# Decayed attention with its value products two gaps behind its scores, and latent attention with its value and logit products transposed

## The chip, the cores and the metric

The kernel runs on one core of a Trainium2 chip. The time is the device time of one launch in microseconds (us). A launch computes four layers one after the other for a batch of eight sequences of 512 tokens: a softmax attention, a quantized feed-forward layer, a decayed attention and a latent attention whose output a layer of routed experts takes up. The change touches the third layer and the first half of the fourth.

## What is computed

The reference of the two parts, cut to what matters (both run over 8 sequences of 512 tokens; the decayed attention's chunks of 128 tokens are taken in pairs by the kernel, as two chunks of 256):

```python
# decayed ("lightning") attention, 16 query heads, 4 key/value heads, head size 64
scores = einsum('bhtd,bhsd->bhts', qi, ki) * mask          # mask: decay, lower triangle
o = einsum('bhts,bhsd->bhtd', scores, vi) + einsum('bhtd,bhde->bhte', qi * q_dec, kv)
kv = blk_dec * kv + einsum('bhtd,bhte->bhde', ki * k_dec, vi)
x = layernorm(x + out @ Wo.T)
# latent attention, 16 heads, K and V of 8 values a head (LAT = 128), 8 experts
V = hs @ v_w + v_b
attn = softmax(Q[..., :8] @ K.T / sqrt(8)); ao = attn @ V
mla_out = concat([ao, zeros]) @ o_w + o_b
probs = softmax(mla_out @ router_w + router_b)             # E = 8; top 2 of them are used
```

## The kernel before

Each layer is a function that writes out the programs of the five engines itself: PE (TensorE), DVE (VectorE), ACT (ScalarE), POOL (GpSimd) and SP (SyncE, which issues DMAs). The work on a sequence is cut into named steps ("keys"). A table, filled by `put(gap, engine, key)`, says in which gap of a round a step stands on its engine; an engine runs its steps in the order of the gaps, and within a gap in the order that a `sorted` gives. One pass of the loop is one round (one sequence). Keys that are put at a gap below `ROUND` belong to the next sequence ("ahead"). There is no timer: a gap has no length of its own. Every step waits by semaphores for the steps it needs, and an engine that waits holds up everything behind it.

**Decayed attention** (`decay_attention`, names `decay_...`), 24 gaps a round. Its keys, with the line of the instruction:

- PE: `T` transposes the input (L859); `Q`, `KV` project a tile of 128 tokens (six matmuls, L110); `QT`, `KT` transpose the rotated result (L874); `S` scores, two matmuls (L893); `A` value products of a block, two keys q = 0 and 1 (L905, L908); `KV2` the state (L916); `IN` its product with the queries (L924); `W` output projection, two halves a token tile (L933).
- DVE: `ROT` rotates a projection into the buffer `rt` (L979), `VC` copies V (L986), `VD` V times decay (L992), `M` the decay product of a score tile, which makes `pt` out of `ps_s` (L1003), `TM`, `OA`, `LA` the outputs (L1009, L1015, L1019), `XH`, `XL` the two parts of the transposed input (L965, L969), `F`, `B`, `G`, `N` residual and normalization of a token tile (L1026 to L1038).
- ACT: `C` empties `QT` and `KT` (L1067, L1071), `KH` the state (L1076), `HA` the output's high part (L1087).
- POOL: `Y0`, `Y1`, `HI`, `LO` finish a rotated unit (L1111, L1116, L1119), `VV` copies V (L1126), `LA` (L1130), `EPS` and `RSTD` (L1134, L1139).

Numbers behind a name are the unit: `Q.1.3` is the second half of the heads, token tile 3; `KV.0` token tile 0; `S.g.c.n` is head group g, chunk c, tile n. Four rules of the code matter. There is one buffer `rt`, so a `ROT` waits until POOL's `LO` of the unit before it is done. The projections, transposes, `KV2` and `W` share three PSUM banks (`ps_m`) in turn, so each waits until the key three places before it in that list is emptied. `A` with q = 0 waits for `M` n = 1 of its block, q = 1 for n = 2. And POOL's first step on `KV.0` overwrites `kr`, which `KV2.3` of the sequence before still reads:

```python
if c == 0 and u in (("KV", 0), ("KV", 1)):
    hold(pool, *pe_s.at(shift(j, -1), "KV2", KVH - 1))
```

**Latent attention** (`latent_attention`, names `mla_...`), 64 gaps a round, each with a score matmul `S` (L1656) for DVE's maximum `M` (L1796), and a shifted one `ST` (L1668) for ACT's exponential `X` (L1899). After every fourth comes the value product `A` (L1677). Between them stand the rest: `T`, `Y` (the projections that give Q and K), `V`, `TM`, `BT`, `CT`, `MT`, `RL` (the router's logits), `MO`, `POS`. They share two PSUM banks in turn. `ML` is the last DVE step that `RL` needs. `V` and `RL` are each 4 token tiles times six matmuls with the tokens' tile as stationary operand: 24 matmuls of 128 columns for `V`, 24 of 8 columns for `RL`.

Of the kernel before, what the change touches and what calls it, by code (L numbers as in the profile page):

```python
# [34 lines left out]
EPS = 1e-5  # L35
# [597 lines left out]
def decay_attention(nc, const, x_in, x_out, w_q, w_kv, w_o, rope_tab, near_tab, from_tab, to_tab, name):  # L633
# [6 lines left out]
    with ctx:  # L640
        sb = lambda n, s, dt=F32: ctx.enter_context(nc.sbuf_tensor(f"{name}_{n}", s, dt))
        sem = lambda n: ctx.enter_context(nc.semaphore(f"{name}_{n}"))
        ident = const["ident"]
# [64 lines left out]
        put(10, "gpsimd", ("VV", 0)); put(15, "gpsimd", ("VV", 1))  # L708
        for g, at in enumerate((12, 14, 22, 25)):
            put(at, "vector", ("VD", g)); put(at + 1, "tensor", ("KV2", g)); put(at + 1, "scalar", ("KH", g))  # L710
        for b, (g, c) in enumerate(blocks):
            at = S0 + 3 * b
            for n in range(3):
                put(at + n, "tensor", ("S", g, c, n)); put(at + n + 1, "vector", ("M", g, c, n))
            for q in range(2):
                put(at + 3 + q, "tensor", ("A", g, c, q))
            if c == 0:
                put(at + 5, "scalar", ("HA", g, 0)); put(at + 5, "vector", ("LA", g, 0))
            else:
                put(at + 4, "tensor", ("IN", g)); put(at + 5, "vector", ("TM", g), ("OA", g))  # L720
                put(at + 6, "scalar", ("HA", g, 1)); put(at + 6, "gpsimd", ("LA", g, 1))
# [690 lines left out]
E_ = 8  # L1412
# [5 lines left out]
def latent_attention(nc, const, x_in, sorted_out, counts, pieces_in, w, name):  # L1418
# [8 lines left out]
    with ctx:  # L1427
# [12 lines left out]
        vb, orow, rrow = sb("vb", [P, LAT]), sb("orow", [P, D]), sb("rrow", [P, E_])  # L1440
# [80 lines left out]
        put(10, "tensor", ("V",), ahead=True); put(12, "vector", ("VB",), ahead=True)  # L1521
# [7 lines left out]
        put(end + 18, "tensor", ("RL",))  # L1529
# [13 lines left out]
        for eng in ("tensor", "vector", "scalar", "gpsimd"):  # L1543
# [6 lines left out]
        emptied = {"T": (dve_s, "XL"), "Y": (dve_s, "YL"), "V": (dve_s, "VB"), "BT": (dve_s, "AO"), "CT": (dve_s, "CL"),  # L1550
                   "POS": (dve_s, "PT"), "MT": (dve_s, "ML"), "MO": (dve_s, "MO"), "RL": (dve_s, "LG"), "TM": (dve_s, "QM")}
# [12 lines left out]
        with nc.Block() as block:  # L1564

            @block.sync
            def _(sp):
                weights = [(raw_y[:, :, :], w["base"].rearrange("(k p) n -> p k n", p=P)), (raw_v[:, :, :], w["v_w"].rearrange("(k p) n -> p k n", p=P)),
                           (raw_r[:, :, :], w["router_w"].rearrange("(k p) n -> p k n", p=P)), (raw_o[:, 0, :], w["o_w"][0:P, :])]
                small = [(yb[:, :], w["base_b"]), (one_rows[:, :], w["one_rows"]), (vb[:, :], w["v_b"].partition_broadcast(P)),  # L1570
# [144 lines left out]
            def _(dve):  # L1715
# [54 lines left out]
                def steps(i, run):  # L1770
                    for key in run:
# [83 lines left out]
            def _(act):  # L1855
# [12 lines left out]
                def steps(i, run):  # L1868
                    for key in run:
# [7 lines left out]
                        elif kind == "YH":  # L1877
# [4 lines left out]
                            op = nc.scalar.activation(yh[:, n, :], ps_m[:, bank["Y", n], :], ACT.Identity, bias=yb[:, n:n + 1], scale=1.0)  # L1882
                        elif kind == "CH":
# [556 lines left out]
```

## Time and profile before

| what | before |
|---|---|
| median of 3 runs | 3339.65 us (3336.1 to 3341.83) |
| profiled execution, its own time | 3345.92 us |
| span of its trace | 3344.2 us |
| decayed attention in it, first to last PE instruction | 1460.8 to about 2170 us |
| one round of it (five in a row) | 84.1 to 87.1 us |
| latent attention, first transpose to the last POOL step | 2190.3 to about 2962 us |
| one round of it | 92.2 to 92.6 us |
| PE busy | 2795.7 us, 84% of the span |

A round is taken from the first transpose of one sequence to that of the next. Both loops run seven rounds, with the work of the first sequence's start ahead of them and of the last one's end behind them. The profiled execution is 6.3 us above the median; 1.7 us of it lie outside the span.

### The profile page before, as it was taken

How to read it: one execution, taken by the hardware profiler on the slowest of the kernel's cores; microseconds unless marked ns; L12 is line 12 of the kernel's file. 1: busy time of each engine (PE TensorE's matmuls, PEld its weight loads, DVE VectorE, ACT ScalarE, POOL GpSimd, SP SyncE). 2: the span in 40 equal slices, each digit the busy share in tenths (PEclk: the TensorE clock that was granted, in tenths of full speed). 3: DMA queues.
4: the chain of work that ended last, by engine and by line, in shares of the span. 5: the costliest groups of instructions: out<-in, count | busy, mean ns of one | idle time of the engine just before them, and what ended most of it. 6: DMA issues, size and time to landing. Idle time of an engine off the chain costs nothing. (4 is left out here: it accounts for less than half of the span.)

```text
span 3344.2 us, 61178 instructions
## 1 busy us (share of the span) xinstructions
PE 2795.7 (84%) x16250; PEld 1983.8 (59%) x16251; DVE 1982.4 (59%) x3657; ACT 1286.5 (38%) x2719; POOL 1071.8 (32%) x1447
## 2 busy tenths in 40 slices
PE   5998999989899948868888888868888888818992
PEld 4676666666666647756666666634544444417992
DVE  3666656566565657755555555566656666535664
ACT  3555554545555512212221221134444444514443
POOL 4334343343434211135555555400111111121225
PEclk8999999999999979989999999979889888969996
DMA  1101111111101121131111010032222221033225
GB/s 62 39 24 43 40 26 40 29 40 35 31 30 30 33 75 38 38 111 29 30 31 31 27 31 22 24 93 51 63 63 63 63 54 53 25 123 120 72 72 194
DMA packets 146407, 175.46 MB, mean 52 GB/s; under 512 B 21002, under 2 KB 109730, under 8 KB 145570
## 3 DMA queue, kind: packets, MB, share of 16 engines
q1 hardware_dynamic: 135076, 149.96, 15.5%
q0 software_dynamic: 6912, 18.96, 1.5%
q10 hardware_dynamic: 4224, 4.19, 0.4%
q8 instruction: 92, 1.51, 0.2%
q14 instruction: 103, 0.84, 0.1%
HBM read 90.89 MB, written 37.06 MB: 38 GB/s over the span
## 5 line engine op out<-in xcount | busy, mean ns | idle before, releaser
L560 ACT ACTIVATE soft_probs<-soft_ps_s,soft_mx 128x512 f32<-128x512 f32 x512 | 347.4, 684 | 395.6 <-DVE soft_mx L479 370.3
L1796 DVE TENSOR_REDUCE mla_mx<-mla_ps_s 128x1 f32<-128x512 f32 x512 | 333.9, 684 | 241.2 <-PE mla_ps_s L1656 210.0
L479 DVE TENSOR_REDUCE soft_mx<-soft_ps_s 128x1 f32<-128x512 f32 x512 | 329.1, 684 | 237.1 <-PE soft_ps_s L389 224.6
L1899 ACT ACTIVATE mla_pt<-mla_ps_t 128x512 f32<-128x512 f32 x512 | 292.6, 600 | 394.9 <-PE mla_ps_t L1668 361.5
L389 PE MATMUL soft_ps_s<-soft_ks,soft_qs 128*128 128x512 f32 x1024 | 309.1, 421 | 13.6 <-ACT soft_probs L560 13.6
L398 PE MATMUL soft_ps_p<-ident,soft_probs 128*128 128x128 f32 x2048 | 266.5, 273 | 12.5 <-issue 6.2
L398 PEld LDWEIGHTS soft_ps_p<-ident,soft_probs 128*128 128x128 f32 x2048 | 236.6, 141 | 47.1 <-issue 7.5
L389 PEld LDWEIGHTS soft_ps_s<-soft_ks,soft_qs 128*128 128x128 f32 x1024 | 170.6, 189 | 147.6 <-issue 59.1
L489 DVE COPY soft_pt<-soft_ps_p 128x512 f32<-128x512 f32 x256 | 175.3, 685 | 137.5 <-PE soft_ps_p L398 132.7
L1656 PE MATMUL mla_ps_s<-mla_stack,mla_pad 128*128 128x512 f32 x512 | 235.2, 466 | 23.7 <-DVE mla_mx L1796 18.6
L407 PE MATMUL soft_ps_a<-soft_pt,soft_v 128*64 128x512 f32 x1024 | 251.8, 613 | 0.0
L1668 PE MATMUL mla_ps_t<-mla_shifted,mla_pad 128*128 128x512 f32 x512 | 224.5, 440 | 27.4 <-ACT mla_pt L1899 25.0
L979 DVE TENSOR_TENSOR decay_rt<-decay_ps_m,decay_rope 128x1024 f32<-128x1024 f32 (+1 forms) x96 | 100.3, 1044 | 177.5 <-PE decay_ps_m L110 111.0
L1656 PEld LDWEIGHTS mla_ps_s<-mla_stack,mla_pad 128*128 128x128 f32 x512 | 104.6, 205 | 166.9 <-DVE mla_mx L1796 75.5
L567 ACT COPY soft_pt<-soft_ps_p 128x512 f32<-128x512 f32 x256 | 149.7, 585 | 82.0 <-PE soft_ps_p L398 69.0
L1111 POOL TENSOR_TENSOR decay_rt<-decay_rt 128x256 f32<-128x256 f32 (+1 forms) x160 | 114.8, 739 | 175.6 <-DVE decay_rt L979 175.6
L588 POOL TENSOR_TENSOR soft_rt<-soft_rt 128x256 f32<-128x256 f32 (+1 forms) x192 | 120.1, 647 | 133.5 <-DVE soft_rt L466 133.5
L1067 ACT CAST decay_qs<-decay_ps_m 128x512 fp32r<-128x512 f32 x128 | 71.5, 588 | 232.0 <-PE decay_ps_m L874 230.6
L1677 PE MATMUL mla_ps_a<-mla_pt,mla_v 128*32 128x512 f32 x1024 | 154.0, 677 | 7.7 <-ACT mla_pt L1899 5.1
L1668 PEld LDWEIGHTS mla_ps_t<-mla_shifted,mla_pad 128*128 128x128 f32 x512 | 102.3, 201 | 96.0 <-ACT mla_pt L1899 82.6
L2313 POOL DMA_INDIRECT answers<-moe_blank,moe_xt x72 | 69.1, 959 | 227.7 <-DVE moe_blank L2234 227.7
L466 DVE TENSOR_TENSOR soft_rt<-soft_ps_m,soft_rope 128x1024 f32<-128x1024 f32 (+1 forms) x96 | 99.6, 1037 | 70.3 <-POOL soft_st L599 38.9
(350 smaller groups left out, 6737.1 us busy)
## 6 DMA issues: line engine op xcount, KB each, us to landing
soft_rrep<-inverse SPq DMA_DIRECT2D x128, 128.0 KB, 2.9
mla_pad<-mla_stack SPq DMA_DIRECT2D x256, 64.0 KB, 2.0
moe_xt<-by_expert SPq DMA_DIRECT2D x72, 129.0 KB, 2.1
soft_ks<-soft_ks SPq DMA_DIRECT2D x64, 128.0 KB, 2.3
decay_ks<-decay_ks SPq DMA_DIRECT2D x64, 128.0 KB, 2.4
raw<-in_L_ffn_w SPq DMA_DIRECT2D x16, 512.0 KB, 8.5
mla_stack<-mla_yh SPq DMA_DIRECT2D x128, 64.0 KB, 2.1
soft_xc<-in_L_attn_x SPq DMA_DIRECT2D x8, 512.0 KB, 4.2
```

Source lines behind the costliest of these rows:

```text
L389: last = nc.tensor.matmul(ps_s[:, s_bank(n), :], qs[:, h, P * t:P * t + P], ks[:, b, g, :], start=(b == 0), stop=(b == 1))
L398: last = nc.tensor.transpose(ps_p[:, c % 2, P * t:P * t + P], probs[:, h % 2, t, P * c:P * c + P], ident[:, :])
L407: last = nc.tensor.matmul(ps_a[HD * s:HD * s + HD, 0, :], v[:, 1, c, HD * g:HD * g + HD], weights_of(2 * p + s, c), start=(c == 0), stop=( ...
L479: op = vv.tensor_reduce(out=mx[:, h, t:t + 1], in_=ps_s[:, s_bank(4 * h + t), :], axis=AX.X, op=ALU.max, negate=True)
L489: op = vv.tensor_copy(weights_of(h, c), ps_p[:, c % 2, :])
L560: op = nc.scalar.activation(probs[:, h % 2, t, :], ps_s[:, s_bank(4 * h + t), :], ACT.Exp, bias=mx[:, h, t:t + 1], scale=1.0, accum_out=rs ...
L567: op = nc.scalar.copy(weights_of(h, c), ps_p[:, c % 2, :])
L1656: last = nc.tensor.matmul(ps_s[:, (4 * t + s + 16 * a) % S_BANKS, :], pad[:, QUADS + a, s, P * t:P * t + P], stack[:, a, :], start=True, s ...
L1668: last = nc.tensor.matmul(ps_t[:, s % 2, :], pad[:, a, s, P * t:P * t + P], shifted[:, a, :], start=True, stop=True)
L1677: last = nc.tensor.matmul(ps_a[32 * s:32 * s + 32, 0, :], v[:, t, 4 * a + s, :], pt[:, t % 2, s, :], start=(t == 0), stop=(t == TT - 1), t ...
L1796: op = vv.tensor_reduce(out=mx[:, a, t, s:s + 1], in_=ps_s[:, (16 * a + 4 * t + s) % S_BANKS, :], axis=AX.X, op=ALU.max, negate=True)
L1899: op = nc.scalar.activation(pt[:, t % 2, s, :], ps_t[:, s % 2, :], ACT.Exp, scale=KPH ** -0.5)
```

## The change

In the decayed attention the table is changed: both `A` of a block go from gaps `at + 3` and `at + 4` to `at + 5`, and what follows on them (`HA`, `LA`, `IN`, `TM`, `OA`, `LA` on POOL) one gap later; `VD`, `KV2` and `KH` of g = 2 and 3 go two gaps later; the four `W` one or two gaps later, but `EPS`, `RSTD`, `N` and `ST` nearer to them. Within a gap DVE now runs `F` first, then `M`, then the rest; before, `M` stood behind the `ROT` and `VC` of its gap. In the latent attention `V` and `RL` have the weights as stationary operand and all 512 tokens as moving columns: six matmuls each. ACT copies the result (`VA` with the bias added, `RC`), PE turns it back with four transposes (`VT`, `RT`), and DVE takes it from there. `V` goes from gap 10 to gap 8 and `VT` stands in gap 11; `RL` goes from `end + 18` to `end + 17`, and `RT` takes its place.

```diff
-        put(10, "gpsimd", ("VV", 0)); put(15, "gpsimd", ("VV", 1))
-        for g, at in enumerate((12, 14, 22, 25)):
+        put(10, "gpsimd", ("VV", 0)); put(16, "gpsimd", ("VV", 1))
+        for g, at in enumerate((12, 14, 24, 27)):
             put(at, "vector", ("VD", g)); put(at + 1, "tensor", ("KV2", g)); put(at + 1, "scalar", ("KH", g))
...
             for q in range(2):
-                put(at + 3 + q, "tensor", ("A", g, c, q))
+                put(at + 5, "tensor", ("A", g, c, q))
...
-        for t, at in enumerate((34, 36, 41, 43)):
+        for t, at in enumerate((35, 37, 43, 45)):
             put(at, "tensor", ("W", t, 0)); put(at + 1, "tensor", ("W", t, 1))
-            put(at + 1, "vector", ("F", t), ("B", t), ("G", t)); put(at + 2, "gpsimd", ("EPS", t), ("RSTD", t))
-            put(at + 3, "vector", ("N", t)); put(at + 4, "sync", ("ST", t))
+            put(at + 1, "vector", ("F", t), ("B", t), ("G", t)); put(at + 1, "gpsimd", ("EPS", t), ("RSTD", t))
+            put(at + 2, "vector", ("N", t)); put(at + 2, "sync", ("ST", t))
...
-            gaps[g, "vector"] = sorted(gaps.get((g, "vector"), []), key=lambda k: k[0] != "F")
+            gaps[g, "vector"] = sorted(gaps.get((g, "vector"), []), key=lambda k: {"F": 0, "M": 1}.get(k[0], 2))
...
-        put(10, "tensor", ("V",), ahead=True); put(12, "vector", ("VB",), ahead=True)
+        put(8, "tensor", ("V",), ahead=True); put(9, "scalar", ("VA",), ahead=True); put(11, "tensor", ("VT",), ahead=True); put(12, "vector", ("VB",), ahead=True)
...
-        put(end + 18, "tensor", ("RL",))
+        put(end + 17, "tensor", ("RL",)); put(end + 17, "scalar", ("RC",)); put(end + 18, "tensor", ("RT",))
...
                         elif kind == "V":
                             pe.wait_ge(weights_split, 2)
+                            last = sum_of_parts(nc, m, lambda k: wvh[:, k, :], lambda k: wvl[:, k, :], lambda k: xth[:, k, :], lambda k: xtl[:, k, :], KD)
+                        elif kind == "VT":
+                            pe.wait_ge(*act_s.at(j, "VA"))
                             for t in range(TT):
-                                tok = slice(P * t, P * t + P)
-                                last = sum_of_parts(nc, m[:, LAT * t:LAT * t + LAT], lambda k: xth[:, k, tok], lambda k: xtl[:, k, tok], lambda k: wvh[:, k, :], lambda k: wvl[:, k, :], KD)
+                                last = nc.tensor.transpose(m[:, P * t:P * t + P], vt[:, P * t:P * t + P], ident[:, :])
```

`RL` and `RT` are changed as `V` and `VT` are. The rest of the diff is the buffers `vt` and `lt` (`lt` is set to zero once at the start, on DVE), the bias `v_b` as a column, and the waits that go with them.

The first place is PE at the end of the decay loop's body, from the last projection's last matmul (`Q.1.3`, L110) to the branch. Before:

```order
L110 MATMUL decay_ps_m<-decay_wqh,decay_xtl 128x512
L853 REGISTER_ALU
L912 REGISTER_ALU
L916 MATMUL decay_ps_m<-decay_vd,decay_kr 64x256 x4
L901 REGISTER_ALU
L905 MATMUL decay_ps_a<-decay_pt,decay_v 64x256 x2
L908 MATMUL decay_ps_a<-decay_pt,decay_v 64x128 x2
L920 REGISTER_ALU
L924 MATMUL decay_ps_i<-decay_qs,decay_kv 64x256 x4
L893 MATMUL decay_ps_s<-decay_qs,decay_ks 128x512 x2
L119 REGISTER_ALU
L119 COMPARE_AND_BRANCH
```

The same place in the changed kernel:

```order
L110 MATMUL decay_ps_m<-decay_wqh,decay_xtl 128x512
L884 REGISTER_ALU
L893 MATMUL decay_ps_s<-decay_qs,decay_ks 128x512 x2
L119 REGISTER_ALU
L119 COMPARE_AND_BRANCH
```

`KV2.2`, one `A` and `IN.0` have moved over the loop's end and now stand behind the transposes of the next round. The second place is PE in the changed kernel between `KV.1` (its last matmul) and the scores of gap 5, where `KV2.3` (L916) now stands; before it stood ahead of `KV.0`, in gap 2.

```order
L110 MATMUL decay_ps_m<-decay_wkh,decay_xtl 128x512
L853 REGISTER_ALU
L912 REGISTER_ALU
L916 MATMUL decay_ps_m<-decay_vd,decay_kr 64x256 x4
L879 REGISTER_ALU
L884 REGISTER_ALU
L893 MATMUL decay_ps_s<-decay_qs,decay_ks 128x512 x2
```

The third place is DVE in gaps 14 to 16 of the changed kernel, from `F.1` (L1026) to `ROT.Q.0.3` (L979), where before `ROT` and `VD` stood ahead of the first `M` and `F.1` in the gap before.

```order
L1003 TENSOR_TENSOR decay_pt<-decay_ps_s,decay_near 128x512
L973 REGISTER_ALU
L977 REGISTER_ALU
L979 TENSOR_TENSOR decay_rt<-decay_ps_m,decay_rope 128x1024
L991 REGISTER_ALU
L992 TENSOR_TENSOR decay_vd<-decay_v,decay_from_end 128x512
L1029 REGISTER_ALU
L1030 BN_STATS decay_st<-decay_xb 128x6
L41 REGISTER_ALU
L1034 BN_AGGR decay_mv<-decay_st 128x2
L997 REGISTER_ALU
L1003 TENSOR_TENSOR decay_pt<-decay_ps_s,decay_near 128x512
```

Behind these rows follow `N.1` (L1038), `M.0.0.2` and `ROT.Q.0.3`.

## Rows read from the trace of the kernel before

**Rows 1.** The page: PE's granted clock in 40 slices of the span, in tenths.

```profile
PEclk8999999999999979989999999979889888969996
```

**Rows 2.** Busy time by stretch: rounds of the decay loop, and the sum of five.

```profile
1700.60:1784.70 84.10, 73.71 (x498) 54.55 (x497) 48.16 (x77) 17.45 (x32) 44.90 (x63) 1.00 0.11 31
1784.70:1871.80 87.10, 76.77 (x498) 56.31 (x497) 48.17 (x77) 17.54 (x32) 44.90 (x63) 0.96 0.11 30
sum 428.00, PE 376.17 PEld 277.51 DVE 241.04 ACT 87.51 POOL 224.50; mean PE 75.23 PEld 55.50 DVE 48.21 ACT 17.50 POOL 44.90
```

**Rows 3.** PE's waits in the decay round 1700.6 to 1784.7.

```profile
PE decay_ps_a L905 <- DVE decay_pt L1003: 8.0, 6, 2.1
PE decay_ps_m L874 <- POOL decay_st L1119: 1.2, 1, 1.2
PE decay_ps_m L874 <- DVE decay_xtl L969: 0.7, 1, 0.7
PE decay_ps_m L933 <- POOL decay_atl L1130: 0.3, 1, 0.3
```

**Rows 4.** Timeline over the loop's end: start, duration, instruction, idle time before.

```profile
1777.68 1.23 DVE L979 TENSOR_TENSOR decay_rt<-decay_ps_m,decay_rope 128x1024 f32<-128x1024 f32 x1 [1.13 <-POOL decay_st L1119]
...
1779.09 1.70 POOL L1111 TENSOR_TENSOR decay_rt<-decay_rt 128x256 f32<-128x256 f32 x2 [0.34 <-DVE decay_rt L979]
...
1781.98 1.27 POOL L1119 TENSOR_TENSOR decay_st<-decay_rt,decay_st 128x512 fp32r<-128x512 f32 x1 [0.18 <-POOL decay_st L1116]
...
1783.28 1.22 DVE L979 TENSOR_TENSOR decay_rt<-decay_ps_m,decay_rope 128x1024 f32<-128x1024 f32 x1 [2.34 <-POOL decay_st L1119]
...
1785.41 0.69 DVE L965 CAST decay_xth<-decay_ps_m 128x512 fp32r<-128x512 f32 x1 [0.31 <-PE decay_ps_m L859]
...
1786.14 0.69 DVE L969 TENSOR_TENSOR decay_xtl<-decay_ps_m,decay_xth 128x512 fp32r<-128x512 f32 x1
...
1786.89 0.66 PE L874 MATMUL decay_ps_m<-ident,decay_st 128*128 128x128 f32 x4 [0.72 <-DVE decay_xtl L969]
...
1790.13 1.12 PE L905 MATMUL decay_ps_a<-decay_pt,decay_v 128*64 128x256 f32 x4 [2.13 <-DVE decay_pt L1003]
```

**Rows 5.** Timeline: POOL's first and last step on `KV.0`.

```profile
1714.15 0.87 POOL L1111 TENSOR_TENSOR decay_kr<-decay_rt 128x128 f32<-128x128 f32 x2 [6.47 <-DVE decay_v L986]
...
1715.92 0.72 POOL L1119 TENSOR_TENSOR decay_st<-decay_kr,decay_st 128x256 fp32r<-128x256 f32 x1 [0.18 <-POOL decay_st L1116]
```

**Rows 6.** Groups by form, round 1700.6 to 1784.7 (`M`; POOL's `LA`), and timeline (`N.1`).

```profile
L1003 DVE TENSOR_TENSOR decay_pt<-decay_ps_s,decay_near 128x512 f32<-128x512 f32 x25 | 16.8, 681 | 0.8 <-PE decay_ps_s L893 0.8
...
L1130 POOL TENSOR_TENSOR decay_atl<-decay_ot,decay_ath 128x512 fp32r<-128x512 f32 x4 | 5.4, 1343 | 1.8 <-ACT decay_ath L1087 1.8
...
1754.57 0.67 DVE L1038 TENSOR_SCALAR decay_xb<-decay_xb,decay_mv,decay_rstd 128x256 f32<-128x256 f32 x1 [1.98 <-POOL decay_rstd L1139]
```

**Rows 7.** Latent attention: one round, a stretch of it, two neighbouring matmuls of 512 columns.

```profile
2523.50:2615.80 92.30, 79.80 (x384) 45.12 (x383) 57.67 (x123) 41.77 (x77) 10.81 (x17) 0.89 0.21 57
...
2538.00:2547.50 9.50, 9.13 (x40) 6.50 (x41) 3.57 (x7) 2.73 (x5) 0.00 (x0) 0.64 0.28 70
...
2547.35 0.39 PE L1656 MATMUL mla_ps_s<-mla_stack,mla_pad 128*128 128x512 f32 x1
2547.58 0.40 PE L1668 MATMUL mla_ps_t<-mla_shifted,mla_pad 128*128 128x512 f32 x1
```

**Rows 8.** Timeline around `V`: the wait ahead, its first matmul, what follows.

```profile
2538.03 0.50 PE L1668 MATMUL mla_ps_t<-mla_shifted,mla_pad 128*128 128x512 f32 x1 [2.20 <-ACT mla_pt L1899]
...
2539.44 0.22 PE L110 MATMUL mla_ps_m<-mla_wvh,mla_xth 128*128 128x128 f32 x1
...
2543.61 1.94 PE L1677 MATMUL mla_ps_a<-mla_pt,mla_v 128*32 128x512 f32 x8
```

**Rows 9.** Timeline around `RL`: its first matmul, and what follows the 24th.

```profile
2592.96 0.27 PE L110 MATMUL mla_ps_m<-mla_wrh,mla_mth 128*128 128x8 f32 x1 [0.90 <-DVE mla_mtl L1788]
...
2596.24 1.94 PE L1677 MATMUL mla_ps_a<-mla_pt,mla_v 128*32 128x512 f32 x8
```

More of the change, by code:

```diff
@@ L1439, in latent_attention @@
         one_rows = sb("one_rows", [P, 1])
-        vb, orow, rrow = sb("vb", [P, LAT]), sb("orow", [P, D]), sb("rrow", [P, E_])
+        vb, orow, rrow = sb("vb", [P, 1]), sb("orow", [P, D]), sb("rrow", [P, E_])
+        vt, lt = sb("vt", [P, SEQ]), sb("lt", [P, SEQ])
         ocol = sb("ocol", [P, KD])
@@ L1569, in _ @@
                            (raw_r[:, :, :], w["router_w"].rearrange("(k p) n -> p k n", p=P)), (raw_o[:, 0, :], w["o_w"][0:P, :])]
-                small = [(yb[:, :], w["base_b"]), (one_rows[:, :], w["one_rows"]), (vb[:, :], w["v_b"].partition_broadcast(P)),
+                small = [(yb[:, :], w["base_b"]), (one_rows[:, :], w["one_rows"]), (vb[:, :], w["v_b"]),
                          (orow[:, :], w["o_b"].partition_broadcast(P)), (rrow[:, :], w["router_b"].partition_broadcast(P)),
@@ L1620, in _ @@
                 pe_s.start(pe)
-                pe.wait_ge(zeroed, 3)
+                pe.wait_ge(zeroed, 4)
                 def steps(i, run):
@@ L1698, in steps @@
                             pe.wait_ge(*dve_s.at(j, "ML", KD - 1))
+                            last = sum_of_parts(nc, m[0:E_, :], lambda k: wrh[:, k, :], lambda k: wrl[:, k, :], lambda k: mth[:, k, :], lambda k: mtl[:, k, :], KD)
+                        elif kind == "RT":
+                            pe.wait_ge(*act_s.at(j, "RC"))
                             for t in range(TT):
-                                tok = slice(P * t, P * t + P)
-                                last = sum_of_parts(nc, m[:, E_ * t:E_ * t + E_], lambda k: mth[:, k, tok], lambda k: mtl[:, k, tok], lambda k: wrh[:, k, :], lambda k: wrl[:, k, :], KD)
+                                last = nc.tensor.transpose(m[:, P * t:P * t + P], lt[:, P * t:P * t + P], ident[:, :])
                         elif kind == "POS":
@@ L1721, in _ @@
                 nc.vector.memset(mrow[:, :, :, :], 0.0).then_inc(zeroed, 1)
-                dve.wait_ge(zeroed, 2)
+                nc.vector.memset(lt[:, :], 0.0).then_inc(zeroed, 1)
+                dve.wait_ge(zeroed, 3)
                 nc.vector.memset(v[:, :, :, KPH:KPH + 1], 1.0).then_inc(zeroed, 1)
-                dve.wait_ge(zeroed, 3)
+                dve.wait_ge(zeroed, 4)
                 def split_weights(*which):
@@ L1789, in steps @@
                         elif kind == "VB":
-                            dve.wait_ge(*pe_s.at(j, "V"))
+                            dve.wait_ge(*pe_s.at(j, "VT"))
                             dve.wait_ge(*pool_s.at(shift(j, -1), "VV"))
-                            op = vv.tensor_tensor(vn[:, :, :], ps_m[:, bank["V",], :].rearrange("p (t n) -> p t n", n=LAT), vb[:, :].unsqueeze(1).broadcast_to([P, TT, LAT]), ALU.add)
+                            op = vv.tensor_copy(vn[:, :, :], ps_m[:, bank["VT",], :].rearrange("p (t n) -> p t n", n=LAT))
                         elif kind == "M":
@@ L1832, in steps @@
                         elif kind == "LG":
-                            dve.wait_ge(*pe_s.at(j, "RL"))
-                            op = vv.tensor_tensor(A3(lg), ps_m[:, bank["RL",], 0:TT * E_].rearrange("p (t e) -> p t e", e=E_), per_expert(rrow), ALU.add)
+                            dve.wait_ge(*pe_s.at(j, "RT"))
+                            op = vv.tensor_tensor(A3(lg), ps_m[:, bank["RT",], :].rearrange("p (t e) -> p t e", e=P)[:, :, 0:E_], per_expert(rrow), ALU.add)
                         else:
@@ L1882, in steps @@
                             op = nc.scalar.activation(yh[:, n, :], ps_m[:, bank["Y", n], :], ACT.Identity, bias=yb[:, n:n + 1], scale=1.0)
+                        elif kind == "VA":
+                            act.wait_ge(*pe_s.at(j, "V"))
+                            act.wait_ge(*pe_s.at(shift(j, -1), "VT"))
+                            op = nc.scalar.activation(vt[:, :], ps_m[:, bank["V",], :], ACT.Identity, bias=vb[:, 0:1], scale=1.0)
+                        elif kind == "RC":
+                            act.wait_ge(*pe_s.at(j, "RL"))
+                            act.wait_ge(*pe_s.at(shift(j, -1), "RT"))
+                            op = nc.scalar.copy(lt[0:E_, :], ps_m[0:E_, bank["RL",], :])
                         elif kind == "CH":
@@ L2417 @@
     host["L1_ffn_one_rows"] = np.tile(ones.reshape(1, VAR * KPH), (1, P // (VAR * KPH))).T
+    host["L1_ffn_v_b"] = host["L1_ffn_v_b"].reshape(P, 1)
     host["L1_ffn_o_b_cols"] = host["L1_ffn_o_b"].reshape(KD, P).T
```

10 lines of the change are left out of this document (5 added, 5 removed).

## The prediction

> **What bounds the kernel now.** I read the granted clock first [rows 1], then each loop by rounds. A decay round takes 84.1 us where PE had its full clock and 85.6 us in the mean of five, and PE is busy in 75.2 of these against 48.2 for DVE, 44.9 for POOL and 17.5 for ACT [rows 2]. So PE sets the pace of the decay loop, and what can be saved there are its waits. In the round at full clock they are nine, 10.2 us by the view [rows 3]: six of `A` for the decay product `M`, 8.0 us, and three others, 2.2 us. The modelled end of a matmul overlaps the next start by about 0.16 us where nothing waits, so each wait costs that much more: 10.2 + 9 x 0.16 = 11.6 us. The rest, 72.5 us, is PE's own work. The latent round takes 92.3 us with PE busy in 79.8 at a clock of 0.89 [rows 7]. There too PE comes first.
>
> **What the change removes in the decay loop.** An `A` two gaps behind its scores finds its `M` done: all six waits go, 8.0 + 6 x 0.16 = 9.0 us a round. The three others are at places that change too, so I take all 11.6 us out and count every wait anew. PE's work also gets some 1 us shorter (estimate): an `A` costs 0.8 us to the next start where a score follows and 0.7 us elsewhere, and eleven pairs of that kind become three.
>
> **What it adds there.** I laid the steps of a round out by their durations. The transposes of a unit need POOL's four steps behind `ROT`, the next `ROT` needs them too, and the changed order leaves PE less to do meanwhile.
> - *Loop's end.* `Q.1.3` needs the bank that `ROT.Q.1.2` empties, `QT.1.2.0` the one that `ROT.Q.1.3` empties. From the end of the one `ROT` to the end of the other are 5.6 us (1778.91 to 1784.50, [rows 4]). Before, `KV2.2`, an `A` and `IN.0` covered that; now PE has in between six projection matmuls at 0.23 us (the spacing in [rows 7]), a score pair of 0.5 and eight transposes of 0.11, in all 2.8 us. Wait: 2.8 us. Then `QT.1.2.1` needs `XL.0`, and DVE has `N.3` (0.6), `M.1.1.1` (0.6), `XH.0` (0.73) and `XL.0` (0.69) before that, 2.6 us against 0.44 of transposes: 2.15 us more, where it now waits 0.72 us [rows 4]. `Q.1.3` itself waits some 0.7 us, since `N.2` stands ahead of `ROT.Q.1.2` and waits for POOL's `RSTD`. Together 5.6 us.
> - *The buffer `kr`.* `KV2.3` now runs behind `KV.1`, and POOL may not begin on `KV.0` before it has read `kr`; now POOL begins as soon as `VC` is done [rows 5]. Queued behind POOL's step: `LO.KV.0`, then `ROT.KV.1` and DVE's whole queue (`TM.1`, `OA.1`, `M.3.0.0`), POOL on `KV.1`, `ROT.Q.0.0`, POOL on `Q.0.0`, `ROT.Q.0.1`. The chain is 2.5 (1714.15 to 1716.64) + 1.1 + 2.5 + 1.25 + 4.0 + 1.2 = 12.6 us (4.0 is the pair of 4.3 of [rows 4] where DVE leaves POOL undisturbed). PE has beside it five score pairs (2.6), two projections (2.8), an `A` pair (1.4) and three transposes (1.3): 8.1 us. Waits: 4.5 us, in two or three pieces.
> - *`KV2.1`.* Its `VD.1` now stands behind `F.1`, which waits for `W.1.1` in the same gap, `M` and `ROT`: 0.4 + 0.6 + 1.2 + 0.7 + 0.1 = 3.0 us against `KT.3` and a score, 1.0 us. Wait: 2.0 us.
> - *`QT.0.3.0`.* `N.1` waits for `RSTD.1` as it does now for 1.98 us [rows 6], but POOL has `LA.2.1` (1.34, [rows 6]) ahead of it besides the four steps: 4.3 + 1.3 + 1.1 = 6.7 us from the end of `ROT.Q.0.2`. `M`, `ROT.Q.0.3` and POOL's steps follow: 13.1 us. PE starts `KV2.1` 0.7 us after that end and has 8.6 us of work. Waits: 3.7 us.
>
> With 0.3 us of small ones that makes 16.1 us. The round at full clock changes by 16.1 - 11.6 - 1.0 = +3.5 us.
>
> **The clock.** The round at 0.96 took 87.1 us, 3.0 us more than the one at 1.00, and the mean lies 1.5 us above it [rows 2]. The one at 0.96 began with waits of 0.72 and 2.13 us close together [rows 4]. The changed round has 2.8 + 2.15 us with 0.44 between them, and three other waits of about 2 us or more. I add 2.2 us (estimate, one and a half more of such falls). So +5.7 us a round, for seven rounds and half of one in the tail: **+43 us**.
>
> **The latent attention.** `V` takes 4.17 us from its first matmul to the `A` behind it [rows 8]. Six matmuls of 512 columns take 1.4 us at the spacing of [rows 7], and in gap 8 they stand just ahead of the 2.20 us in which PE now waits for ACT [rows 8], so nothing of them is left on the path. The four transposes remain, 0.44 us, with 0.1 us of a wait; `VA` on ACT lies beside them. Saved: 3.6 us. If the 2.20 us were not open to `V`, its 1.4 us would stay and 2.2 us be saved. `RL` takes 3.28 us [rows 9]; six matmuls and four transposes take 1.8 us, but `RC` lies between them (0.6 us), covered by a score and a shifted product that would otherwise have run in the wait ahead of `RL`: 0.6 us saved. The stretch around `V` had a clock of 0.64, after that 2.20 us wait [rows 7]; the wait shrinks to under 1 us. From the `A` behind `V` at 2543.61 [rows 8] to 2547.35, where matmuls are 0.23 us apart again, are 3.7 us, of which half clock costs 1.9 us; I take half of that as saved, 0.9 us. Sum: -5.1 us a round, seven times: **-36 us**. The zeroing of `lt` on DVE stands ahead of PE's start: under +0.7 us, the time of a DVE step of that size in [rows 6].
>
> For the six matmuls the Trainium skill, page "TensorE: Matmul & The Clock Gate", section "Back-to-back issue gap", gives about 81 ns for one of 128 columns in a steady stream and 131 ns for one of 512. By it `V` would fall only from 1.9 to 0.8 us, and the latent rounds would gain some 17 us less; the rows show 174 and 230 ns, and I go by them.
>
> **Sum.** 43 - 36 = +7 us on the profiled time of 3345.9, so the same on the median of 3339.65, which lies 6.3 us lower: **3346 us**, near no change.
>
> **Rivals.**
> - *A, slower: the clock falls after each long wait.* Place: the decay loop behind the loop's end, behind `QT.0.0.0` and behind `QT.0.3.0`. One fall costs 1.4 to 1.5 us (3.0 us in the round at 0.96 [rows 2], which I take for two of them). For: the fall after the 2.20 us wait in the latent round, in every round. Against: the decay loop's own 2.13 us wait brings one in some rounds only, and one round none. With four falls more instead of one and a half the decay loop costs +9 us a round, +68 in all: 3370. It decides from two more falls a round on. Chance 0.25. (The Trainium skill, same page, section "HAM oscillation", says that idle gaps of PE throttle it again and make every piece of work start cold; the trace agrees where `V` stands, with 0.64.)
> - *B, faster: my chains are too long.* If `M`'s waits go and the four new places hold no more than 11 us, the decay round is 2 us shorter, -15 us, and the latent gain stands: 3290. For: PE's order has slack that I may have given away at each place, and the first of them starts from a state that I carried over a round. Against: every link is a wait in the code with a duration in the rows. Half way, with +2 us a decay round, it is 3318. Chance of this side 0.27 in all.
> - *C: `V` finds no room in the 2.20 us.* Results of PE's matmuls reached DVE and ACT late there, and if PE itself was held, `V` only moves the hold. Latent gain 2.5 us smaller a round, +17: 3362. Chance 0.1.
>
> My forecast has 0.38, with a range of its own of 3332 to 3358. The cases with their tails give faster by over 0.2% (6.7 us, about what a measurement of this kernel can tell from no change) 0.33, within it 0.22, slower 0.45. The range 3300 to 3374 leaves out the far ends of A and B, 2 in 10.
>
> **What would show it.** In PE's waits of a decay round the row of L905 for L1003 is gone; instead L874 waits for DVE's L979 or POOL's L1119, for DVE's L969 by about 2 us, L916 for L992 by about 2 us; POOL's first `kr` step of a round waits for PE's L916 form; a round of 88 to 92 us. In the latent round PE's 2.2 us wait is filled, a round takes about 87 us. I am wrong if the decay round is below 86 us (the chains), or the latent round is above 90 us (`V` not covered, or its gain given back where DVE's routing steps set the pace).

## The result, and the profile after

The changed kernel takes **3359.46 us** (median of 5 runs, 3353.95 to 3365.86) against 3340.16 us for the kernel before in the same session (5 runs): ratio 1.0051, 95% interval 1.0038 to 1.0065. It is 0.5% slower, by 19.3 us. The forecast was 3346 us; the result lies inside its range of 3300 to 3374, and 1 us above the narrower range of 3332 to 3358 that it gave its own case. Two terms make up the difference to before, and they are read here and below by stages: the decay stage, from its first transpose to that of the latent stage, and the latent loop, from the first transpose of the first sequence to that of the last one. They are differences of starts read to 0.1 us.

| us | before | forecast change | after |
|---|---|---|---|
| decay stage | 729.5 | +43 | 771.4 (+41.9) |
| a late decay round | 85.6 | +5.7 | 92.1 (+6.5) |
| latent loop, seven rounds | 610.8 | -36 | 589.2 (-21.6) |
| a late latent round (last four) | 92.5 | -5.1 | 88.8 (-3.7) |
| span | 3344.2 | | 3364.1 |

So the decay term was right in its sum, and the latent one too large. The page, granted clock by slice, to be held against [rows 1]:

```profile
PEclk8999999999999979989999999979999999958996
```

Windows of one decay round and one latent round (us, then busy time and instructions of PE, weight loads, DVE, ACT and POOL; granted clock, DMA share, GB/s), the partners of [rows 2, 7]:

```profile
1799.10:1891.20 92.10, 78.22 (x497) 57.85 (x496) 46.82 (x77) 17.46 (x32) 44.35 (x63) 0.93 0.10 28
2553.60:2642.90 89.30, 74.49 (x356) 39.11 (x355) 57.59 (x123) 42.87 (x79) 10.85 (x17) 0.92 0.22 59
```

PE's waits of that decay round (line that waits, releaser; us in total, times, longest), the partner of [rows 3]:

```profile
PE decay_ps_m L874 <- POOL decay_st L1119: 4.2, 2, 2.4
PE decay_ps_m L874 <- DVE decay_rt L979: 2.9, 2, 2.3
PE decay_ps_s L893 <- DVE decay_pt L1003: 2.2, 2, 1.8
PE decay_ps_m L916 <- DVE decay_vd L992: 1.9, 1, 1.9
PE decay_ps_m L874 <- DVE decay_xtl L969: 1.4, 1, 1.4
PE decay_ps_m L110 <- DVE decay_rt L979: 1.0, 2, 0.6
```

The row of L905 for L1003 is gone, as forecast: no `A` waits for its `M`. In its place stand ten waits, 13.6 us in the view and 15.2 with the 0.16 us of overlap for each. The timeline says where seven of them are (start, duration, instruction, idle time before): at `QT.1.2.0`, `QT.1.2.1`, `S.3.0.2`, `QT.0.0.0`, `QT.0.0.1`, `KV2.1` and `QT.0.3.0`. Two `A` stand among the lines, the first behind the loop's end and one at full clock.

```profile
1802.47 1.11 PE L874 MATMUL decay_ps_m<-ident,decay_st 128*128 128x128 f32 x4 [2.34 <-DVE decay_rt L979]
...
1804.99 1.12 PE L874 MATMUL decay_ps_m<-ident,decay_st 128*128 128x128 f32 x4 [1.42 <-DVE decay_xtl L969]
...
1806.04 1.12 PE L905 MATMUL decay_ps_a<-decay_pt,decay_v 128*64 128x256 f32 x4
...
1826.12 0.74 PE L893 MATMUL decay_ps_s<-decay_qs,decay_ks 128*128 128x512 f32 x2 [1.76 <-DVE decay_pt L1003]
...
1831.91 0.66 PE L874 MATMUL decay_ps_m<-ident,decay_st 128*128 128x128 f32 x4 [1.86 <-POOL decay_st L1119]
...
1833.17 1.12 PE L874 MATMUL decay_ps_m<-ident,decay_st 128*128 128x128 f32 x4 [0.60 <-DVE decay_rt L979]
...
1857.27 1.08 PE L916 MATMUL decay_ps_m<-decay_vd,decay_kr 128*64 128x256 f32 x8 [1.94 <-DVE decay_vd L992]
...
1858.83 0.60 PE L905 MATMUL decay_ps_a<-decay_pt,decay_v 128*64 128x256 f32 x4
...
1869.47 1.09 PE L874 MATMUL decay_ps_m<-ident,decay_st 128*128 128x128 f32 x8 [2.35 <-POOL decay_st L1119]
```

Four matmuls of `A` take 1.12 us behind the loop's end and 0.60 us elsewhere: PE runs at 1.2 GHz there, and again behind `QT.0.0.1` and `QT.0.3.0`, in each of the last five rounds. Before, the granted clock fell four times in five rounds.

POOL's first step on `KV.0` waits for `KV2.3`, as forecast:

```profile
POOL decay_kr L1111 <- PE decay_ps_m L916: 5.8, 1, 5.8
```

In the latent round the first five of PE's waits are:

```profile
PE mla_ps_s L1659 <- DMA mla_pad<-mla_stack: 3.1, 1, 3.1
PE mla_ps_s L1659 <- DVE mla_mx L1802: 2.4, 2, 1.9
PE mla_ps_m L110 <- DVE mla_mtl L1794: 2.0, 1, 2.0
PE mla_ps_m L1710 <- POOL mla_before L1966: 1.8, 1, 1.8
PE mla_ps_t L1671 <- ACT mla_pt L1913: 1.6, 4, 0.8
```

The wait of `ST` for ACT, 2.20 us in [rows 8], is down to 0.8 us: `V` fills it, as forecast (0.8 is the longest of the four in the last row). But the first row is new. The timeline from `V` on, then at `RL`:

```profile
2565.41 0.40 PE L110 MATMUL mla_ps_m<-mla_xth,mla_wvh 128*128 128x512 f32 x1
...
2572.26 0.39 PE L1671 MATMUL mla_ps_t<-mla_shifted,mla_pad 128*128 128x512 f32 x1
2575.73 0.50 PE L1659 MATMUL mla_ps_s<-mla_stack,mla_pad 128*128 128x512 f32 x1 [3.08 <-DMA mla_pad<-mla_stack]
...
2576.82 1.65 PE L1680 MATMUL mla_ps_a<-mla_pt,mla_v 128*32 128x512 f32 x8
2578.41 0.80 PE L1659 MATMUL mla_ps_s<-mla_stack,mla_pad 128*128 128x512 f32 x1
...
2620.87 0.40 PE L110 MATMUL mla_ps_m<-mla_mth,mla_wrh 128*8 128x512 f32 x1 [2.00 <-DVE mla_mtl L1794]
...
2624.85 1.09 PE L1680 MATMUL mla_ps_a<-mla_pt,mla_v 128*32 128x512 f32 x8
```

The same score `S.0.0.0` in the kernel before, and the stretch from `RL` on in both (before, then after):

```profile
2549.10 0.50 PE L1656 MATMUL mla_ps_s<-mla_stack,mla_pad 128*128 128x512 f32 x1 [1.13 <-DVE mla_mx L1796]
...
2592.90:2602.40 9.50, 9.44 (x47) 7.24 (x48) 3.28 (x10) 1.75 (x5) 0.00 (x0) 0.64 0.00 0
```

```profile
2620.80:2630.30 9.50, 9.43 (x48) 5.08 (x48) 4.04 (x14) 3.59 (x7) 0.00 (x0) 0.82 0.00 0
```

Counted from the round's start, the last shifted score ahead of `S.0.0.0` starts at 18.7 us (2572.26 - 2553.6) where it started at 24.1 (2547.58 - 2523.5, [rows 7]): 5.4 us are gained by there. `S.0.0.0` itself starts at 22.1 us against 25.6: the last of the four DMAs that it needs lands 22.0 us into the round before and 21.9 after, and 2 us of the gain end in that wait. Behind it `A` takes 1.65 us instead of 1.06: the clock falls. A few scores later the gain is down to 2.2 us, and it stays so up to `RL`, which brings the other 1.5 us of the late rounds' 3.7 (mean of four rounds).

### The profile page after: what moved, and what is told of

Its sections match the earlier page's. It is cut to its first block and busy times, and to the rows that moved or that the text cites. A ratio compares the mean times of both kernels' runs of the same rounds, so it can differ in the third digit from the quotient of the medians.

```text
span 3364.1 us, 60829 instructions
## 1 busy us (share of the span) xinstructions
PE 2773.1 (82%) x16026; PEld 1949.6 (58%) x16027; DVE 1976.8 (59%) x3658; ACT 1295.4 (39%) x2735; POOL 1069.5 (32%) x1447
## 5 line engine op out<-in xcount | busy, mean ns | idle before, releaser
L1671 PE MATMUL mla_ps_t<-mla_shifted,mla_pad 128*128 128x512 f32 x512 | 217.6, 427 | 17.8 <-ACT mla_pt L1913 15.4
L1003 DVE TENSOR_TENSOR decay_pt<-decay_ps_s,decay_near 128x512 f32<-128x512 f32 x192 | 130.2, 685 | 107.6 <-PE decay_ps_s L893 104.9
L874 PE MATMUL decay_ps_m<-ident,decay_st 128*128 128x128 f32 x640 | 104.1, 299 | 76.3 <-POOL decay_st L1119 38.5
L979 DVE TENSOR_TENSOR decay_rt<-decay_ps_m,decay_rope 128x1024 f32<-128x1024 f32 (+1 forms) x96 | 100.2, 1043 | 108.0 <-POOL decay_st L1119 93.7
L893 PE MATMUL decay_ps_s<-decay_qs,decay_ks 128*128 128x512 f32 x384 | 134.4, 437 | 15.6 <-DVE decay_pt L1003 15.6
```

The lines of the kernel that those rows point to most:

```text
L1671: last = nc.tensor.matmul(ps_t[:, s % 2, :], pad[:, a, s, P * t:P * t + P], shifted[:, a, :], start=True, stop=True)
```

## Experiments

Each ratio is to the kernel before, run in the same session. The stage times are those of each profiled execution. The five runs with `M` first and nothing else changed in the decay loop have 688.5 to 692.4 us there, so differences of a few us between single executions say nothing.

| run | us | ratio, 95% interval | decay stage | latent loop |
|---|---|---|---|---|
| latent part alone | 3318.8 | 0.9926 (0.9905 to 0.9946) | 729.5 | 589.2 |
| decay part alone | 3388.3 | 1.0132 (1.0110 to 1.0154) | 771.0 | 612.4 |
| changed, `KV2.3` early | 3331.3 | 0.9962 (0.9941 to 0.9983) | 744.3 | 588.8 |
| before, `M` first | 3307.1 | 0.9894 (0.9874 to 0.9913) | 692.4 | 609.9 |
| `M` first and latent part | 3278.2 | 0.9813 (0.9797 to 0.9830) | 689.8 | 588.8 |
| changed, old order in a gap | 3351.2 | 1.0030 (1.0017 to 1.0043) | 760.8 | 589.6 |
| `W` later | 3288.9 | 0.9850 (0.9833 to 0.9866) | 696.4 | 593.1 |
| scatters later | 3301.1 | 0.9880 (0.9864 to 0.9897) | 692.3 | 610.9 |
| one step moved in each loop | 3299.0 | 0.9860 (0.9843 to 0.9878) | 728.0 | 572.3 |
| `A` later alone | 3340.2 | 0.9992 (0.9981 to 1.0003) | 753.6 | 586.4 |
| `RL` turned alone | 3285.8 | 0.9829 (0.9811 to 0.9848) | 688.5 | 596.9 |
| `S.0.0.0` behind `A.2.2` | 3259.8 | 0.9761 (0.9745 to 0.9776) | 691.6 | 573.6 |

**The two halves apart.** `decay_attention` of the one kernel with `latent_attention` of the other.

> The latent part as changed, the decayed attention as before. Theory L (the latent gain is cut in its own round, by a wait of 3.1 us for the padded tile's DMA and a fall of the clock behind it): the latent stage takes 21 us less than before as in the changed kernel, so 3319 us, ratio 0.9937. Rival (the forecast's -36 us holds, and the changed decay loop disturbs what comes after it): 3304 us, ratio 0.989.

> The decayed attention as changed, the latent part as before. If the stages are independent: +41 us, 3381 us, ratio 1.0123, with decay rounds of 92.1 us. Rival (they are not independent): the two single changes do not add up to the +19.3 us of the whole within 5 us.

The stage times are those of the changed kernel or of before within 0.5 us, but for 1.6 us in the latent loop of the second run. By the ratios the halves give -0.0074 and +0.0132, together +0.0058, against +0.0051 for the whole. They are independent, and each is looked at alone from here on.

**`KV2.3` early.** POOL finds `kr` free.

```diff
-        for g, at in enumerate((12, 14, 24, 27)):
+        for g, at in enumerate((12, 14, 24, 25)):
```

> The changed kernel with VD.3, KV2.3 and KH.3 two gaps earlier, so that KV2.3 again runs ahead of KV.0 and POOL has not to wait for kr. Theory K (POOL's wait for kr delays the chain up to Q.T.0.0 by 4.5 us, and the clock falls behind it): the waits of QT.0.0.0 and QT.0.0.1 (2.8 us) go and the half clock behind them (1.4 us) too, a decay round of 88 to 89 us, 25 us less than the changed kernel: 3334 us. Rival (the chain of the four POOL steps is late anyway, from the wait at the loop's end): the waits only move, round 91 to 92 us, 3355 to 3360 us.

3331.3 us, the decay stage 27.1 us shorter: the size expected. Late rounds take 87.9 us. Not all waits at this place go, however: that of `S.3.0.2` does, that of `QT.0.0.0` shrinks from 1.86 to 1.3 us, `QT.0.0.1` keeps its 0.6, and the fall of the clock moves to the wait of `KV2.1`. Of the 4.7 us there (with the overlap) 2.5 are due to `kr`; 2.2 stay.

**`M` first alone.** The kernel before with one line of the change:

```diff
-            ... key=lambda k: k[0] != "F")
+            ... key=lambda k: {"F": 0, "M": 1}.get(k[0], 2))
```

> Before with DVE's order inside a gap alone changed: M ahead of ROT, VC and VD. Theory M (most of the 8.0 us that A waits for M is M standing behind ROT of its gap; a ROT delayed by one M of 0.68 us is covered): three of six waits shrink, decay round 2 to 3 us shorter, 3320 us. Rival (PE is one M ahead or behind everywhere, what A gains QT loses, since POOL's four steps start 0.68 us later): round within 1 us of before, 3333 to 3347 us.

3307.1 us, 1.1% faster than before, and nearly twice what was expected. One round, and PE's waits in it:

```profile
1764.50:1845.00 80.50, 74.06 (x497) 54.50 (x496) 48.33 (x76) 17.44 (x32) 44.94 (x62) 1.00 0.12 33
```

```profile
PE decay_ps_m L874 <- POOL decay_st L1119: 2.4, 2, 1.8
PE decay_ps_m L933 <- POOL decay_atl L1130: 1.6, 1, 1.6
PE decay_ps_m L874 <- DVE decay_xtl L969: 0.9, 1, 0.9
```

Here too the row of L905 for L1003 is gone, all six waits, with `A` at its old gaps. The longest wait left is 1.8 us, and the round has its full clock. So the reordering inside a gap does by itself what the change moved `A` for.

**`M` first with the latent part.**

> Before with DVE's M first inside a gap, and with the latent part as changed. If the two gains are independent (-36 us and -24 us by the single runs): 3282 us, ratio 0.982. Rival (the later start of the latent stage or a clock effect takes part of it): above 3292 us.

3278.2 us: the gains add up.

**The changed kernel with the old order in a gap.** The same line taken back.

> The changed kernel with only DVE's order inside a gap put back (M last again). Theory S (both remedies cure the same wait of A for M, so with A two gaps behind M the M-first order has nothing left to save there and only delays ROT and VD by 0.7 us each): the wait of KV2.1 (2.1 us) and about 0.7 us at each of the four places go, decay round 88 to 89 us, 3333 us. Rival (with M last the scores' three banks come free late, S then waits for M): round 92 to 95 us, 3360 us or more.

3351.2 us, 8 us less than the changed kernel (the intervals of the two ratios touch); the decay stage is 10.6 us shorter. `M` first, worth 37 us where `A` stands close, is worth nothing, rather -8, where `A` is two gaps behind. No `A` waits for its `M` here either: the move does that too. But the expected gain of 26 us did not come either: PE's first waits are now

```profile
PE decay_ps_s L893 <- DVE decay_pt L1003: 6.6, 2, 5.0
PE decay_ps_m L874 <- DVE decay_rt L979: 2.9, 2, 2.3
```

A score waits 5.0 us for an `M` that frees its bank. The rival was half right: with `M` last the wait moves from the value product to the score.

**`A` later alone.** To `KV2.3` early, `W`, `EPS`, `RSTD`, `N` and `ST` at their gaps of before:

```diff
-        for t, at in enumerate((35, 37, 43, 45)):
+        for t, at in enumerate((34, 36, 41, 43)):
...
-            put(at + 2, "vector", ("N", t)); put(at + 2, "sync", ("ST", t))
+            put(at + 3, "vector", ("N", t)); put(at + 4, "sync", ("ST", t))
```

> The changed kernel with KV2.3 early as in the earlier run and with W, EPS, RSTD, N and ST at their gaps of before: what is left of the decay loop's change is A two gaps behind its scores with what hangs on it, KV2.2 two gaps later, and M first. Theory W (the waits of KV2.1, 2.1 us, and QT.0.3.0, 2.5 us, and a fall of the clock behind each come from F.1 and N.1 standing where W.1 was moved to): both go, the loop's end (4.1 us of waits and a fall) stays: round 82 to 83 us against 88.0 with KV2.3 early alone, the whole near 3300 us. Rival (those two waits belong to A's move): round 86 us or more, 3320 us.

3340.2 us. Theory W fell: late rounds take 88.7 us, not 82 to 83, as the rival has it (86 us or more). The wait of `QT.0.3.0` is gone, but `W` now waits for what `A` delivers late and for a bank, and `KV2.1` keeps 1.5 of its 1.9 us:

```profile
PE decay_ps_m L933 <- POOL decay_atl L1130: 2.3, 1, 2.3
PE decay_ps_m L933 <- DVE decay_rt L979: 1.6, 1, 1.6
PE decay_ps_m L916 <- DVE decay_vd L992: 1.5, 1, 1.5
```

The stage times now split the decay term: `M` first -37.1 (692.4 - 729.5), `A` with `KV2.2` two gaps later +61.2 (753.6 - 692.4), `W` and `N` moved along with them -9.3 (744.3 - 753.6), `KV2.3` behind `KV.1` +27.1 (771.4 - 744.3). Sum +41.9. The terms hold in this order only: in the old order inside a gap `A` and all that moved with it cost 31.3 us (760.8 - 729.5), and `M` first on top of that 10.6.

**`W` later, with `M` first.** Gaps 42 and 44 for token tiles 2 and 3, `ST` at `at + 3`.

> M first and the latent part as changed, and W of token tiles 2 and 3 one gap later (their waits for LA.3.1 are 1.8 and 0.4 us a round with M first). If that wait is only W's place: 1.5 to 2 us a round less, 3270 us. Rival (F.3 and N.3 come closer to the loop's end and hold up ROT there, as in the changed kernel): 3282 us or more.

3288.9 us, 10.7 us more than without; the decay stage is 6.6 us longer. The 1.6 us of L933 go, but `QT.0.3.0`, which stood behind that wait, now waits 2.1 us for POOL itself, and PE falls to 1.2 GHz behind it. That is the rival's size, but only in part its mechanism: at the loop's end the waits grow by 1.2 us. The latent loop's 4.3 us more are not explained.

**The scatters later.** POOL writes the rows of a sequence to their experts by eight indirect DMAs, the scatters. Here they start behind the score `S.3.3.3` of the next sequence.

```diff
                             if c == 0 and t == 0:
+                                if not isinstance(j[0], int):
+                                    hold(pool, *pe_s.at(shift(j, 1), "S", 3, 3, 3))
```

> M first and the latent part as changed, and in the loop POOL starts the eight indirect scatters of a sequence only behind the score S.3.3.3 of the next one, some 17 us later. Theory H (DVE and ACT get PE's results 2.2 us late at 12 to 14.6 us of a latent round because POOL's indirect DMAs run then): DVE and ACT get S.3.2.1 and ST.2.1.1 within 0.3 us of their end, YH.0 runs at about 13 us instead of 15.1, the padded tile lands 2 us earlier and PE's wait for it shrinks from 3.1 to about 1 us; the hold shows up at 22 to 34 us of the round instead. Round 1 to 2 us shorter if it is covered there, about the same if not. Rival (the hold belongs to PE's own work there, A.2.0 behind Y.0): it stays at 12 to 14.6 us, and the round is unchanged.

In the changed kernel `S.3.2.1` starts at 2564.38 us and DVE's `M.3.2.1`, which has waited for it, at 2567.32; ACT with it:

```profile
2564.38 0.50 PE L1659 MATMUL mla_ps_s<-mla_stack,mla_pad 128*128 128x512 f32 x1
...
2567.32 1.29 DVE L1802 TENSOR_REDUCE mla_mx<-mla_ps_s 128x1 f32<-128x512 f32 x2 [2.70 <-PE mla_ps_s L1659]
2567.35 0.60 ACT L1913 ACTIVATE mla_pt<-mla_ps_t 128x512 f32<-128x512 f32 x1 [3.03 <-PE mla_ps_s L1659]
```

With the scatters later the same pair is 0.54 us apart, and what was slow is now where the scatters are:

```profile
2401.49 0.50 PE L1659 MATMUL mla_ps_s<-mla_stack,mla_pad 128*128 128x512 f32 x1
...
2402.03 1.29 DVE L1802 TENSOR_REDUCE mla_mx<-mla_ps_s 128x1 f32<-128x512 f32 x2 [1.30 <-PE mla_ps_s L1659]
...
2411.95 0.60 ACT L1913 ACTIVATE mla_pt<-mla_ps_t 128x512 f32<-128x512 f32 x1 [3.02 <-issue]
```

```profile
PE mla_ps_t L1671 <- issue: 4.8, 2, 2.9
```

Theory H holds on the place and the padded tile (PE's wait for it 3.1 us before, 2.3 now, though PE comes there sooner). Not on the time: at the new place PE itself is held, 4.8 us a round, a late round takes 92.2 us and the whole 3301.1 us against 3278.2. The rival (PE's own work) fell: the hold moved.

**One step moved in each loop.** `S.0.0.0` behind `TM.3` and `A.2.2`; in the decay loop `QT.1.1` from gap 22 to 23.

```diff
+            if g == 15:
+                put(g, "tensor", ("S", 0, 0, 0), ahead=True)
+            if g != 14:
+                put(g, "tensor", ("S", *unit(m)), ahead=s_ahead)
...
-            ("Q", 1, 1): (19, 22)
+            ("Q", 1, 1): (19, 23)
```

> M first and the latent part as changed (3278 us), with one step moved in each loop; the two are read by their stages. Latent: S.0.0.0, which waits 3.1 us for the padded tile's DMA, stands behind TM.3 and A.2.2. Theory P (that wait holds up PE work that is ready): 1.5 us of it are filled, the wait is 1.5 us, latent round 86.5 to 87 us instead of 88.5. Rival (DVE and the later steps wait for S.0.0.0 in turn, or the clock is what costs): 88 us or more. Decay: QT.1.1.0 and QT.1.1.1 one gap later, where PE waits 1.9 us for POOL. Theory: the wait is only their place, round 79 us instead of 80.5. Rival (their ACT copies free a buffer that POOL's next HI needs, so that the wait comes back at QT.1.2.0): 80.5 us or more.

In the latent loop theory P holds: late rounds 85.3 us, the loop 16.5 us shorter, and PE waits nowhere for the padded tile; more than the 1.5 us expected, as the clock no longer falls behind it (granted 0.96). In the decay loop the theory fell: the stage is 38 us longer, late rounds 85.4 us, by one new wait, of `KV2.2` for a bank that a `ROT` empties (the rival expected it at `QT.1.2.0`):

```profile
PE decay_ps_m L916 <- DVE decay_rt L979: 5.1, 1, 5.1
```

**`RL` turned, `V` as before**, with `M` first.

> M first (3278 us with both latent parts as changed), V as before, only RL turned. Theory (V's cut work of 5.4 us a round is worth only 2.4 because the padded tile's DMA and the clock take the rest, RL's is worth the other 1.5): latent round 90.8 to 91.2 us against 92.3 with neither and 88.5 with both, 3295 us. Rival by the forecast's sizes (V 4.5, RL 0.6): latent round 91.7 to 92 us, 3303 us.

Late rounds 89.3 us against 92.5 with neither and 88.8 with both. The loop gains 13.0 us (609.9 to 596.9) by `RL` and 8.1 more by `V`; the intervals of the two whole times overlap. By this run `RL` would be worth 3.2 us a late round and `V` 0.5 on top of it; by the timeline of the changed kernel it is 1.5 and 2.2. The two are not independent: with one product less in the list the two banks alternate otherwise, and PE waits 3.0 us for one at `T.0` where it waited 1.4 us at `T.1`.

With that wait the round stands otherwise to POOL's scatters: they start 0.6 us ahead of it, where they start 1.9 us behind its start in the changed kernel. The stretch of `V`, which is not changed, now has its full clock and no wait above 1.2 us; from its first matmul to the `A` behind it are 2.7 us, not the 4.2 of [rows 8], and `S.0.0.0` comes at 22.1 us as in the changed kernel:

```profile
2575.70 0.22 PE L110 MATMUL mla_ps_m<-mla_wvh,mla_xth 128*128 128x128 f32 x1
...
2578.42 1.06 PE L1682 MATMUL mla_ps_a<-mla_pt,mla_v 128*32 128x512 f32 x8
```

So most of what this run gains in the round lies at `V`, not at `RL`, and what it gains at `RL`, some 2.3 us, goes into the wait of `T.0`. That the place of the scatters is behind it is likely, but not shown. How the 3.7 us divide stays open. At `RL`'s own place both traces show more than the 0.6 us of the forecast.

**The best of them**: `M` first, the latent part as changed, `S.0.0.0` behind `A.2.2`.

> M first in the decay loop, the latent part as changed, and S.0.0.0 behind TM.3 and A.2.2 in the latent loop; QT.1.1 stays at its gap. If the decay round is 80.5 us as with M first alone and the latent round 85.3 us as in the run before: 3278 - 7 x 3.2 = 3256 us, ratio 0.974. Rival (the latent round of 85.3 us came with the slower decay stage ahead of it): 88.5 us a round, 3278 us.

3259.8 us, 2.4% faster than before and 3.0% faster than the changed kernel. A decay and a latent round:

```profile
1762.20:1842.80 80.60, 74.12 (x498) 54.55 (x497) 48.38 (x76) 17.44 (x32) 44.94 (x62) 1.00 0.12 33
2549.00:2634.40 85.40, 71.96 (x354) 37.53 (x355) 57.51 (x123) 42.52 (x79) 10.82 (x17) 0.96 0.23 62
```

## Why the prediction was right, and where it was not

**Waits removed in the decay loop: right.** No `A` waits for `M`. What the prediction did not ask is which part of the change removes them. It priced `A`'s move and DVE's new order together; the runs show that either does it alone, that the order gains 37 us by it, and that `A`'s move costs more than it gains, with the new order or without.

**Waits added: right in sum, 15.2 us against 16.1, in part by luck.** With the overlap: loop's end 2.5 + 1.6 + 0.8 = 4.9 (forecast 5.6); `kr` 1.9 + 2.0 + 0.8 = 4.7 (4.5, in three pieces); `KV2.1` 2.1 (2.0); `QT.0.3.0` with two small ones before it 2.5 + 0.6 + 0.6 = 3.7 (3.7). POOL waits for `KV2.3`, but the run with `KV2.3` early shows that `kr` is behind 2.5 of its 4.7 us only. `KV2.1` keeps 1.5 of its 1.9 us with `F.1` at its old gap, so `F.1` is not its main cause. The wait of `QT.0.3.0` does go with `W`, `RSTD` and `N` at their old gaps, but that pays nothing, since waits of `W` take its place.

**The clock: too small, and PE's own work.** The clock falls three times a round, at the places and by the mechanism of rival A; that is 2.2 falls a round more than before, where the forecast had one and a half and A's own condition was two. In [rows 2] a clock of 0.96 cost 3.0 us; one of 0.93 then costs some 5.5 us a round (estimate, by the clock lost times the length of the round), 4.0 more than the 1.5 us of before, against +2.2 forecast. Taking out the 15.2 and these 5.5 us leaves 71.4 of the 92.1 us as PE's own work, against 72.5 before: the 1 us less of the forecast. With waits of +3.6 (forecast +4.5) a late round is 6.5 us longer (+5.7), not rival A's 9.

**The sum of the decay term: right by luck.** Seven rounds were to bring 40 us and the tail behind them 3. They brought 33.3 (615.6 - 582.3), since the first round became 3.2 us shorter and the second only 3.7 longer, and the tail 8.6 (155.8 - 147.2). Why is not shown.

**The latent term: the mis-sized one, -36 against -21.6.** Three steps of it:
- "Nothing of them is left on the path" and "Saved: 3.6 us" a round, and 0.9 for the clock. `V` itself did what was said, and rival C is refuted: 5.4 us are gained by `S.0.0.0`. But the step did not ask what is late next. PE had come to `S.0.0.0` only after the padded tile's DMA, which waits for ACT's and DVE's `YH.0` and `YL.0`; now PE comes there first, waits 3.1 us, and the clock falls behind it. With `TM.3` and `A.2.2` run in that wait the loop was 16.5 us shorter. That is shown.
- `RL`, "0.6 us saved". At its own place it is 1.5 to 2.3: the forecast counted the clock only at `V`. The stretch behind `RL` had a clock of 0.64 too, with `A` at 1.94 us in [rows 9] and 1.09 now, and the new one has 0.82 in one round and 1.00 in the next.
- "Seven times". The first round gained nothing (60.1 us before, 60.8 after), since PE already stood 5.0 us waiting for the padded tile there. The second gained 2.5 us; `S.0.0.0` came no earlier in it (20.5 us into the round, 20.1 before), and PE waited 3.3 us for the tile. With seven rounds of the late ones' 3.7 us it would be 26.

The whole time of 3359 us lies near rival C's 3362. That is chance too: C's mechanism, a `V` that finds no room, did not occur.

The Trainium skill, page "TensorE: Matmul & The Clock Gate", section "Back-to-back issue gap", with its shorter spacings would have made the latent gain some 17 us smaller (the prediction's estimate), near the -21.6 measured. It would have been right by chance: the spacing of 512-column matmuls in the trace of the changed kernel is 0.23 us, and what was lost was lost in a wait and in the clock behind it.

## What to carry to other kernels

A change that moves a step and also reorders its neighbour needs a price for each: here the one-line reorder was worth -37 us and the move +79 on top of it; without the reorder the move cost 31. When a wait is filled or work ahead of it cut, look for the next thing that is not made by that engine; here a DMA whose landing hung on two other engines took 2 us of 5.4 back and the clock 1.3 more, and moving ready work ahead of it returned them (late rounds of 85.3 us instead of 88.8). A step put one gap later because PE waits there is no safe gain: `QT.1.1` turned 1.8 us of wait into 5.1 elsewhere, and `W` one gap later cost 6.6 us of the decay stage. Changing one place can gain at another: in the run with `RL` alone most of the gain came up around `V`, where nothing was changed.

## What the runs showed of the hardware

While POOL issues its eight indirect scatters and up to 2 us after, instructions of PE, ACT and DVE start up to 3 us late, with a releaser long done or with none that the profile shows, and this moves with the scatters. The Trainium skill, page "SBUF — State Buffer", section "Who interferes with whom", says that a DMA never contends with a compute engine and that any DMA is separate from the engines' ports. The trace shows that around indirect scatters this cannot be taken to mean that engines run undisturbed. Which resource is shared stays open; no run here separates the scatters' descriptors from their transfers.

The granted clock was steady from round to round: 1.00 in the last four decay rounds with `M` first, whose longest wait is 1.8 us (80.5 us each; the two ahead of them, with the same waits, took 82.0 and 82.1), and 0.93 in those of the changed kernel. There PE fell to 1.2 GHz at the same three places each time: at the wait of 2.3 us of `QT.1.2.0`, behind those of 1.9 and 0.6 us of `QT.0.0.0` and `QT.0.0.1`, and behind that of 2.4 us of `QT.0.3.0`. The three cost some 5.5 us a round (the estimate above).
